# Clears, rows of ones, the first inner stacks and the experts' weights in another order, with the tables outside the loop laid out anew

## The diff under test

It touches five things. The clears of the third pair of stacks go from VectorE to ScalarE. The rows of ones of the first two key stacks go out ahead of the second block's stack, the third one behind it, with a semaphore each. The third block's stack waits for the first block's second shift row. The first B0 attention is projected at head 1 of its slot, where it was head 3, and its stack is loaded in two halves of 8 heads, as that of the first A is. The experts' weights come in 16 pieces in step 10, where they came in two loads ahead of the loop. The tables of lead-in and tail move some entries by one to three heads; in the loop's own tables only one normalisation of `B1` moves by a head.

```diff
+WEIGHTS_STEP = 10
+BY_HALVES = (0, 4)
 TENSOR_WORK:
-    "maxima A0": [(7, "project", "A", 2, "Y"), (7, "values", "A", 2, "Y"), (10, "shift0", "A", 0, "Y")],
+    "maxima A0": [(7, "project", "A", 2, "Y"), (9, "values", "A", 2, "Y"), (10, "shift0", "A", 0, "Y")],
-    "attend A2": [(0, "norm1", "A", 0, "Y"), (1, "shift1", "A", 2, "Y"), (3, "project", "B0", 0, "Y"),
+    "attend A2": [(0, "norm1", "A", 0, "Y"), (1, "project", "B0", 0, "Y"), (3, "shift1", "A", 2, "Y"),
-    "next B0": [(2, "shift1", "B0", 1, "Y"), (4, "route", "A", 2, "Y"), (4, "turn1", "B1", 0, "X"),
-                 (6, "project", "B1", 2, "Y"), (9, "values", "B0", 2, "Y"), (9, "context", "B1", 0, "X"), (11, "shift0", "B1", 1, "Y"), (11, "mix", "B", 0, "X"), (14, "turn0", "B0", 1, "X")],
+    "next B0": [(2, "shift1", "B0", 1, "Y"), (3, "route", "A", 2, "Y"), (4, "turn1", "B1", 0, "X"),
+                (4, "project", "B1", 2, "Y"), (7, "values", "B0", 2, "Y"), (8, "context", "B1", 0, "X"), (10, "shift0", "B1", 1, "Y"),
+                (11, "mix", "B", 0, "X"), (15, "turn0", "B0", 1, "X")],
...
 SyncE, stack_heads, after each load:
+                        if known(k) and k == WEIGHTS_STEP:
+                            piece = 6 * ("B0", "B1", "A").index(kind) + 2 * RUNS.index((c, n)) + (dst is ks)
+                            if piece < 2 * NE:
+                                load_expert_part(piece)
...
-            for b in range(2):
-                store_parts(0, "A", b)
-                sp.wait_ge(zeroed, b + 1)
-                sp.wait_ge(zeroed_act, b + 1)
-                if b == 0:
-                    stack_first()
-                else:
-                    stack_heads(0, "A", b)
-            sp.wait_ge(first_stacked, 96)
+            store_parts(0, "A", 0)
+            sp.wait_ge(zeroed, 1)
+            sp.wait_ge(zeroed_act, 1)
+            stack_by_halves(0, "A", 0)
+            store_parts(0, "A", 1)
             sp.wait_ge(onerow_set, 1)
-            sp.wait_ge(zeroed, 4)
-            for i in range(3):
+            sp.wait_ge(zeroed, 2)
+            for i in range(2):
                 ones_rows(i)
+            sp.wait_ge(zeroed_act, 2)
+            stack_heads(0, "A", 1)
+            sp.wait_ge(zeroed_act, 4)
+            ones_rows(2)
             store_parts(0, "A", 2)
+            sp.wait_ge(shift_in[1], 16)
             stack_heads(0, "A", 2)
...
-            for kind in ("B0", "B1"):
-                store_parts(0, kind, 0)
-                stack_heads(0, kind, 0)
+            store_parts(0, "B0", 0)
+            stack_by_halves(0, "B0", 0)
+            store_parts(0, "B1", 0)
+            stack_heads(0, "B1", 0)
             store_parts(0, "A", 4)
             stack_heads(0, "A", 4)
-            sp.dma_start(w1[:, :, :], fw1.rearrange("e p f -> p e f")).then_inc(w_in, 16)
-            sp.dma_start(w2[:, :, :].rearrange("p e (c n) -> p e c n", c=FC), fw2.rearrange("e (c p) n -> p e c n", p=128)).then_inc(w_in, 16)
...
 TensorE, ahead of a slot of the lead-in:
+                if slot[0] == "attend A2":
+                    pe.wait_ge(ones_in[1], 16)
                 if slot[0] == "attend A0":
-                    pe.wait_ge(ones_in, 16 * 3)
+                    pe.wait_ge(ones_in[0], 16 * 2)
...
 ScalarE:
+                if slot[0] == "maxima A0":
+                    for stack in (qs[2], ks[2]):
+                        clear(stack)
 VectorE:
-            clear(qs[2])
-            clear(ks[2])
```

More of the change, by code:

```diff
@@ L286, in sandwich_kernel @@
         zeroed_act = sem("zeroed_act")
-        ones_in = sem("ones_in")
+        ones_in = [sem(f"ones_in{i}") for i in range(2)]
         pool_const = sem("pool_const")
@@ L399, in ones_rows @@
             def ones_rows(i):
-                sp.dma_start(ks[i][SHIFT:SHIFT + 2, :, :], onerow[:, :]).then_inc(ones_in, 16)
+                sp.dma_start(ks[i][SHIFT:SHIFT + 2, :, :], onerow[:, :]).then_inc(ones_in[i // 2], 16)
             def store_parts(k, kind, off):
@@ L408, in store_parts @@
                 sp.dma_start(scratch[r].rearrange("c d h n -> (d h) c n"), parts[r][:, :, :]).then_inc(parts_out[r], 16)
+            def load_expert_part(n):
+                e = n // 2
+                if n % 2 == 0:
+                    sp.dma_start(w1[:, e, :], fw1[e]).then_inc(w_in, 16)
+                else:
+                    sp.dma_start(w2[:, e, :].rearrange("p (c n) -> p c n", c=FC), fw2[e].rearrange("(c p) n -> p c n", p=128)).then_inc(w_in, 16)
             def stack_heads(k, kind, off):
@@ L419, in stack_heads @@
                                      scratch[r, first:first + n].rearrange("c d h n -> (c d) h n")).then_inc(stacked[r], 16)
-            def stack_first():
-                sp.wait_ge(parts_out[0], 16)
+                        if known(k) and k == WEIGHTS_STEP:
[3 more added lines that the diff above has]
+            def stack_by_halves(k, kind, off):
+                i, r = place(kind, k, off), ring3(kind, k, off)
+                wait(sp, parts_out[r], 16 * (turn3(kind, k, off) + 1))
+                wait(sp, e_ready, 16 * (i - 2))
                 for half in range(2):
@@ L427, in stack_first @@
                         for dst, first in ((qs, 0), (ks, 6 - n)):
-                            sp.dma_start(dst[0][KD * c:KD * (c + n), heads, :],
-                                         scratch[0, first:first + n, :, heads].rearrange("c d h n -> (c d) h n")).then_inc((first_stacked, stacked[0])[half], 16)
+                            sp.dma_start(dst[r][KD * c:KD * (c + n), heads, :],
+                                         scratch[r, first:first + n, :, heads].rearrange("c d h n -> (c d) h n")).then_inc((first_stacked, stacked[r])[half], 16)
             def step(k):
@@ L601, in _ @@
             pool.tensor_tensor(row_parts[:, 2, :], row_rest[:, :], row_parts[:, 1, :], ALU.subtract).then_inc(row_split, 1)
-            start(*((split_parts, "A", 3, n) for n in range(3)), (invert_std, "a", 0), (add_to_x, 0), (invert_std, "y", 0), (invert_inner_std, 0), (invert_std, "x", 4), (spread_sum, "A", 0),
+            start(*((split_parts, "A", 3, n) for n in range(3)), (invert_std, "a", 0), (add_to_x, 0), (invert_std, "y", 0), (invert_inner_std, 0), (spread_sum, "A", 0), (invert_std, "x", 4),
                   *((split_parts, "B0", 0, n) for n in range(3)),
@@ L733, in scores @@
                 i, r = place(kind, k, off), ring3(kind, k, off)
-                if known(i) and i == 0:
-                    if h % HALF == 0:
-                        pe.wait_ge((first_stacked, stacked[0])[h // HALF], 96)
+                if known(i) and i in BY_HALVES:
+                    if h == 0:
+                        pe.wait_ge(first_stacked, 96 * (BY_HALVES.index(i) + 1))
+                    elif h == HALF:
+                        pe.wait_ge(stacked[r], 96 * (turn3(kind, k, off) + 1))
                 elif h == 0:
@@ L970, in _ @@
                 "maxima A0": [(8, save_qk, "A", 2, 0), (8, save_qk, "A", 2, 1), (8, save_qk, "A", 2, 2),
-                              (8, save_v, "A", 2), (12, save_shift, "A", 0, 0), (13, send_shift, "A", 0, 0)],
+                              (10, save_v, "A", 2), (12, save_shift, "A", 0, 0), (13, send_shift, "A", 0, 0)],
                 "attend A0": [(2, save_shift, "A", 0, 1), (3, send_shift, "A", 0, 1), (8, save_norm_x, 3), (10, save_heads, "A", 0, 0),
@@ L976, in _ @@
                               (11, save_shift, "A", 2, 0), (12, send_shift, "A", 2, 0), (10, save_heads, "A", 1, 0), (15, scale_inner, 0)],
-                "attend A2": [(0, save_norm1, 0), (2, save_shift, "A", 2, 1), (3, send_shift, "A", 2, 1),
-                              (2, save_heads, "A", 1, 1), (4, save_qk, "B0", 0, 0), (4, save_qk, "B0", 0, 1),
-                              (5, save_qk, "B0", 0, 2), (9, save_v, "B0", 0), (11, save_shift, "A", 3, 0), (12, send_shift, "A", 3, 0),
+                "attend A2": [(0, save_norm1, 0), (1, save_qk, "B0", 0, 0), (1, save_qk, "B0", 0, 1), (2, save_qk, "B0", 0, 2),
+                              (2, save_heads, "A", 1, 1), (3, save_shift, "A", 2, 1), (4, send_shift, "A", 2, 1), (9, save_v, "B0", 0), (11, save_shift, "A", 3, 0), (12, send_shift, "A", 3, 0),
                               (10, save_heads, "A", 2, 0), (13, save_qk, "B1", 0, 0), (13, save_qk, "B1", 0, 1), (13, save_qk, "B1", 0, 2)],
@@ L984, in _ @@
                               (10, save_heads, "A", 3, 0)],
[L985 to L996, removed]
-                "next B1": [(2, save_shift, "B1", 1, 1), (3, send_shift, "B1", 1, 1), (2, save_heads, "B0", 1, 1), (5, save_norm2, 0), (5, save_v, "B1", 2),
-                            (7, save_norm1, 3), (9, save_qk, "B0", 3, 0), (9, save_qk, "B0", 3, 1), (10, save_qk, "B0", 3, 2),
-                            (11, save_shift, "B0", 2, 0), (12, send_shift, "B0", 2, 0), (12, save_context, "B0", 1),
-                            (10, save_heads, "B1", 1, 0)],
@@ L1001, in _ @@
```

(63 more changed lines are left out.)

## What the kernel has to compute

```python
x = x + _layernorm(_L0_attn_ref(_layernorm(x), Wq, Wk, Wv))          # "A": one attention per block
x = x + _layernorm(_L0_ffn_ref(_layernorm(x), ...))

def _L0_ffn_ref(x, ...):
    n1 = _ln(x, ln1_g, ln1_b)
    mha_probs = softmax(mean(n1, axis=1) @ mha_rw + mha_rb)           # "route"
    q, kk, v = (einsum('btd,mdhk->mbhtk', n1, w) + b for ...)         # m = 0, 1: "B0", "B1"
    attn = softmax(einsum('mbhtk,mbhsk->mbhts', q, kk) / sqrt(KD))
    ctx = einsum('mbhts,mbhsk->mbthk', attn, v)
    mha_out = einsum('mbthk,mhkd->mbtd', ctx, mha_wo) + mha_bo
    x = x + einsum('mbtd,bm->btd', mha_out, mha_probs)                # "mix"
    n2 = _ln(x, ln2_g, ln2_b)
    topk_p, topk_i = top_k(softmax(mean(n2, axis=1) @ ffn_rw + ffn_rb), 2)
    h = gelu(einsum('btd,bkdf->bktf', n2, fw1[topk_i]))
    return x + einsum('bktd,bk->btd', einsum('bktf,bkfd->bktd', h, fw2[topk_i]), topk_p / sum(topk_p))
```

## The kernel as it stood

| what | value |
|---|---|
| median of 3 runs | 872.95 us (872.19 to 873.81) |
| the profiled execution's own time | 874.4 us |
| its span in the profile | 872.6 us |
| TensorE matmul busy | 794.3 us, 91% |
| VectorE busy | 720.6 us, 83% |
| ScalarE busy | 625.5 us, 72% |
| GpSimd busy | 265.2 us, 30% |
| granted TensorE clock, mean | 0.984 |

### Profiler output for the unedited kernel

One profiled execution on the slowest core, in us unless ns is written; L12 is line 12 of the kernel. 1 busy time (PEld: TensorE's weight loads), 2 busy tenths in 40 slices (PEclk: granted clock), 3 DMA queues, 4 the chain that ended last, 5 costly groups with the idle time before them and its releaser, 6 DMA issues. The chain is left out here.

```text
span 872.6 us, 24893 instructions
## 1 busy us (share of the span) xinstructions
PE 794.3 (91%) x7652; PEld 527.5 (60%) x7652; DVE 720.6 (83%) x1857; ACT 625.5 (72%) x1386; POOL 265.2 (30%) x420
## 2 busy tenths in 40 slices
PE   4788688999999999999999999999999999998995
PEld 2454455666666666666666656575756566555884
DVE  5767587899999999999999998989897877782766
ACT  4356476787878877778777878777777777767651
POOL 4213342242323323242323332333142231100333
PEclk9999899999999999999999999999999999999999
DMA  7621434232222222222222322222231432300011
GB/s 183 108 49 28 88 92 144 75 93 69 82 76 83 79 75 84 76 73 85 78 81 71 88 73 81 78 80 82 69 94 38 105 80 61 76 16 3 22 33 42
DMA packets 57087, 65.25 MB, mean 75 GB/s; under 512 B 6180, under 2 KB 50853, under 8 KB 52517
## 3 DMA queue, kind: packets, MB, share of 16 engines
q1 hardware_dynamic: 55300, 63.74, 27.5%
q10 hardware_dynamic: 1728, 0.79, 0.4%
HBM read 42.69 MB, written 20.97 MB: 73 GB/s over the span
## 5 line engine op out<-in xcount | busy, mean ns | idle before, releaser
L1105 DVE TENSOR_REDUCE rowmax<-s_ps 128x2 f32<-128x512 f32 x768 | 503.2, 680 | 88.2 <-PE s_ps L741 85.9
L868 ACT ACTIVATE probs<-e_ps 128x512 f32<-128x512 f32 x768 | 444.4, 595 | 163.0 <-PE e_ps L751 151.3
L741 PE MATMUL s_ps<-ks,qs 126*128 126x256 bf16 x1536 | 299.3, 277 | 20.1 <-DVE rowmax L1105 12.7
L751 PE MATMUL e_ps<-qs,ks 128*128 128x256 bf16 x1536 | 298.1, 276 | 19.0 <-ACT probs L868 9.2
L769 PE MATMUL o_ps<-probs,vext 128*32 128x256 f32 x3072 | 209.4, 391 | 0.7 <-ACT probs L868 0.7
L751 PEld LDWEIGHTS e_ps<-qs,ks 128*128 128x128 bf16 x1536 | 117.8, 98 | 136.0 <-ACT probs L868 56.0
L741 PEld LDWEIGHTS s_ps<-ks,qs 126*128 126x128 bf16 x1536 | 146.6, 99 | 54.8 <-DVE rowmax L1105 25.0
L769 PEld LDWEIGHTS o_ps<-probs,vext 128*32 128x32 f32 x3072 | 81.0, 110 | 76.4 <-issue 31.5
L370 POOL TENSOR_TENSOR rest<-qk,parts 128x512 f32<-128x512 f32 x47 | 54.5, 1160 | 220.3 <-ACT parts L908 220.3
L378 POOL TENSOR_TENSOR parts<-rest,parts 128x512 bf16<-128x512 f32 x47 | 54.6, 1162 | 3.8
L874 ACT ACTIVATE heads_out<-o_ps 128x256 f32<-128x256 f32 x96 | 35.6, 370 | 5.7 <-PE o_ps L769 5.7
(11 more groups left out here) (136 smaller groups left out, 856.2 us busy)
## 6 DMA issues: line engine op xcount, KB each, us to landing
part_scratch<-parts SPq DMA_DIRECT2D x48, 384.0 KB, 2.8
qs<-part_scratch SPq DMA_DIRECT2D x47, 192.0 KB
ks<-part_scratch SPq DMA_DIRECT2D x47, 192.0 KB
qs<-part_scratch SPq DMA_DIRECT2D x47, 128.0 KB
ks<-part_scratch SPq DMA_DIRECT2D x47, 128.0 KB
qs<-part_scratch SPq DMA_DIRECT2D x49, 64.0 KB
ks<-part_scratch SPq DMA_DIRECT2D x49, 64.0 KB
out<-result SPq DMA_DIRECT2D x16, 128.0 KB, 1.8
```

The costliest lines, as they stand in the source:

```text
L741: last = pe.matmul(s_ps[(r + h) % 3][:, q * T:(q + 1) * T], qs[r][0:SHIFT, h, q * 128:(q + 1) * 128], ks[r][0:SHIFT, h, :], start=True, st ...
L751: last = pe.matmul(e_ps[h % 2][:, q * T:(q + 1) * T], ks[r][:, h, q * 128:(q + 1) * 128], qs[r][:, h, :], start=True, stop=True)
L868: act.activation(probs[:, h, :], e_ps[h % 2][:, :], ACT.Exp).then_inc(e_done, 1)
L1105: dve.tensor_reduce(rowmax[:, h // HALF, :, h % HALF:h % HALF + 1], s_ps[(ring3(kind, k, off) + h) % 3][:, :].rearrange("p (q n) -> p q n" ...
```

## Measured

Run time went down by 2.8%.

| | before | after |
|---|---|---|
| median | 873.38 us (4 runs, 872.19 to 873.84) | 847.98 us (4 runs, 847.54 to 848.96) |
| ratio | | 0.972, 95% interval 0.9698 to 0.9742 |
| span of the profiled execution | 872.6 us | 846.5 us |
| TensorE matmul busy | 794.3 us | 784.3 us |
| VectorE busy | 720.6 us | 701.2 us |

The kernel became 25.4 us faster; 10 us were forecast, and the range (857 to 869) does not hold the time. The page of the changed kernel, parts 1 and 2, has VectorE with 19.4 us less work in all, though it lost only two clears of 1.76 us; that is the first sign that its instructions themselves became shorter.

The account below looks back on a forecast made before the run. TensorE was taken as the limit in the loop, so gains lay in lead-in and tail: 3 + 2.5 + 4 + 1 + 1 = 11.5 us, less about 1.5, gives 10 us, so 863 us, between 857 and 869.

Parts of the forecast that it names:

- opening step: In the loop, TensorE is the limit and the change leaves it nearly as it is; no gain counted there.
- The loop: Loop steps between lead-in and tail: TensorE is the limit, left nearly as it is, no term in the sum.
- The inner stack: Lead-in: projection two heads sooner and stack in halves take 4 of TensorE's 6.0 us wait for the first inner stack.
- The third block's stack standing back until the shift row is in: Lead-in: the third block's stack waits until the first shift rows have landed, counted as 2.5 us gained.
- The weights: 16 loads of 128 KB in step 10 replace two large ones ahead of the loop, about 1 us gained there.
- the way to slower: Step 10: weight loads on SyncE's queue delay paced stacks; with late tail tables, near 877 us; slower by over 0.2%: 0.06.
- The first slot: Lead-in: clears on ScalarE, values two heads later, two rows of ones sent earlier; the slot ends about 3 us sooner.
- The tail: Behind the loop: TensorE's largest wait is 4.1 us for exponentials; tables nearer the loop's give 0 to 2, counted 1 us.
- The discount of 1.5 us for waits elsewhere: Whole kernel: about 1.5 us taken off the summed gain of 11.5 us for waits that turn up elsewhere.

## Afterwards

### Why the prediction was wrong

The forecast was 863 us, by 10 us of gain in the lead-in and the tail; measured were 847.98 us, 25.4 us less than before. The direction was right. It failed first on its opening step, that TensorE is the limit in the loop and the change leaves the loop nearly as it is; then on the sizes of nearly all other terms, and on the sign of the tail's.

- **The loop: counted as 0, worth 11.8 us.** This is the largest term, and the main cause of the miss. The change has one entry in the loop's own tables that looks like nothing: VectorE's scaling of the inner block in slot B1 comes one head earlier. In the kernel before, this scaling ran beside GpSimd's `rest` and took 1.44 us for two instructions that take 0.60 otherwise; VectorE then ran late into GpSimd's next instruction, where a 0.16 us instruction took 0.97, and TensorE waited for row maxima and a context, 0.89 us in three waits that the changed kernel does not have. The slot took 15.51 us, 14.46 after, in each of 11 steps. With this one entry changed alone, the kernel before fell from 871.86 to 862.63 us. With only the other loop entry changed (TensorE's transposes one head later) it stayed at 871.96 us. With both, the slot is another 0.19 us shorter than with VectorE's alone. The prediction argued from TensorE being busy for most of the loop; the 0.89 us in a slot of 15.51 in which it was not busy recurred 11 times, and was a VectorE delay. The Trainium skill, "SBUF — State Buffer", section "Who interferes with whom", says that a VectorE instruction in its two-port mode, which a tensor_scalar between SBUF tensors can enter, and GpSimd shut each other out for a whole instruction, and that one with two SBUF inputs meets GpSimd's reads as well. The trace agrees: the scaling ends 0.08 us after GpSimd's `rest`, and the 0.97 us instruction, whose two tensor inputs both lie in SBUF, 0.03 us after GpSimd's `parts`. The row for `context`, which reads PSUM and one SBUF tensor, takes 0.28 us beside `parts` and 0.28 without it.
- **The inner stack: counted as 4 us of a wait of 6.0, worth 6.** With the projection at head 3 and the whole stack put back, the kernel took 854.23 us and lost 6.1 us of its lead in the trace, and the wait was back with 5.74 us. The change thus takes the whole wait away, not two thirds of it. What the earlier projection and the loading in halves each give was not run apart.
- **The third block's stack standing back until the shift row is in: counted as 2.5 us, worth about 4.3.** With SyncE's wait for the shift row left out, and nothing else, the kernel took 852.19 us. The mechanism was right: the shift row and 768 KB of stack loads met. The wait of TensorE itself was 2.97 us, but its slot became 4.3 us longer; TensorE's busy time for the same 130 matmuls grew from 14.26 to 16.17 us there, and the granted clock was 0.84 against 0.93 with the stand-back. These 1.9 us, which went with the lower clock, are the part that the term left out.
- **The weights: counted as 1 us, worth 3.5 to 5.** Of the two waits for shift rows in the kernel before (2.7 and 3.5 us) the prediction put the second nowhere. It belonged to the weights: the row sent at 129.90 was waited for until 136.78, behind two loads of 1 MB. With the weights ahead of the loop again the kernel took 852.5 us, and TensorE waited 3.34 us at the same place; in the next slot it waited for nothing, but took 15.56 us for the matmuls that take 14.09 in the changed kernel, at a granted clock of 0.90 against 1.00. In step 10 the sixteen small loads cost nothing that the trace shows (slots of 15.90 and 14.46 us there, the first 15.90 before too), so the way to slower that the prediction named for them did not occur.
- **The first slot: counted as 3 us, worth 1.2 to 2.4 by the traces (1.65 between the two kernels).** Clears on ScalarE and later values did what was said of them (the middle maximum came 3.30 us earlier), and the rows of ones stopped being last. The first shift row then was last, with a wait of 3.44 us, so about half of the gain did not reach the shifted scores. This is read from the traces and was not run apart; what held up that shift row stays open.
- **The tail: counted as a gain of 1 us, in truth a cost of 2 to 3.** With the tail's old tables the changed kernel took 844.92 us, and 3.0 us less between the same two slots in the traces. The projection right behind the routing product on the same bank waited 2.8 us in three places for VectorE's read, and the transposes of the context 3.5 us in three others; the old tables have neither wait. Slower was named as a possibility there, for slot ends, but as the unlikely side.
- **The discount of 1.5 us for waits elsewhere:** the waits that turned up are the first shift row's and the tail's, told in the two entries above.

By the leads in the traces, 11.8 (loop) + 6.1 + 4.8 + 3.5 + 1.65 (lead-in) less 2.3 (tail) is 25.6 us, against 25.4 between the medians. That they meet so closely is partly luck. In the traces of the runs that leave one part out, 0.5 of the 4.8 us arose ahead of what was left out, and the 3.5 us would be 5.1 without a stretch in which that execution happened to be granted a clock of 1.00 and the changed kernel's 0.91; with 4.3 and 5.1 the sum is 26.7 us.

### What to carry to other kernels

In a diff of long tables, look first for the entries that lie inside the loop, however small: an entry that moves by one head is multiplied by the number of steps. Where VectorE and GpSimd both work, compare the longest with the median duration of each VectorE group (shortest, median and longest were 252, 342 and 1272 ns here): a long maximum points to a neighbour that holds it up, and moving the entry by one head was worth 9.2 us. It is a lead and no proof: in the loop's slot A another scaling of the same line takes 0.81 us beside GpSimd's `parts` once a step, in both kernels, and there TensorE waits no more than 0.2 us. Small transfers on which TensorE waits are better sent ahead of the big ones, even from another engine's queue: the order was worth 4.2 us in one place here, and keeping the large loads out of the way 4.5 in another.

### What the runs showed of the hardware

- A VectorE scaling of 0.34 us took up to 1.27 us beside GpSimd's elementwise work, and a 0.16 us instruction took up to 1.18 us, both in the kernel before. Row maxima, which are most of VectorE's time, were not held up: all 768 took 0.62 to 0.70 us, with and without GpSimd's work beside them.
- A shift row of 8 KB, sent from ScalarE's queue, was awaited 6.9 us after its issue (129.90 to 136.78) when SyncE's 2 MB of weights were on their way.
- A wait cost more than its length where the granted clock fell with it: the slot behind the 3.34 us wait for a shift row took 15.56 us for 149 matmuls at a granted clock of 0.90, and 14.09 at 1.00 in the changed kernel, with no wait in either. From 90 to 120 us the granted clock was 0.84 before and 1.00 after, and the levels that it mixes are 1.2 and 2.4 GHz. In the kernel before this stretch holds the wait of 6.0 us for the inner stack.
